# Four banks for score products beside the experts, two for gate and up, and values and gates projected earlier in a slot

### Which function is being tuned?

```python
xn = _layernorm(x, axis=-1)
x = x + L0_attn(xn) + L0_ffn(xn)
xn = _layernorm(x, axis=-1)
x = x + L1_attn(xn) + L1_ffn(xn)
# L0_attn: 16 heads of 16, scores between the heads of one token
scores = jnp.einsum('bshd,bsgd->bshg', q, k) / np.sqrt(D_K)
attn = jax.nn.softmax(scores, axis=-1)
context = jnp.einsum('bshg,bsgd->bshd', attn, v).reshape(B, S, NUM_HEADS * D_K)
# L0_ffn: depth 8, 255 gates, 256 leaves
gate = jax.nn.sigmoid(q_flat @ routers.T)
ret = (_leaf_probs(gate) @ leaf_values).reshape(Bv, Tv, d)
# L1_ffn: eight experts, top 2, and a shared one of twice the width
g = jnp.einsum('nh,ehf->enf', xf, gate_w)
u = jnp.einsum('nh,ehf->enf', xf, up_w)
y = jnp.einsum('enf,efh->enh', jax.nn.silu(g) * u, down_w)
```

### Which lines change?

`WIDE` now holds for every tile, so `max0` and `exp0` always run four units in one pass. The ring beside the experts has four banks, `GU` (banks of gate and up) falls from three to two. `vg0`, the projection of the next tile's values and gates, moves from behind `clow0` to between `max0` and `exp0`. VectorE fills the own rows of the first stack later, and the first stack's four key loads are issued by ScalarE's queue instead of SyncE's.

```diff
--- before.py
+++ after.py
@@ -61,7 +61,7 @@
 ROWS_0 = DK + TG
 QUAD = H * UT
 MX = Q4 * MAXR
-WIDE, NARROW = 4, 2
+WIDE = 4
 ROWS_1 = ROWS + MAXR + OWN
 
 
@@ -76,10 +76,10 @@
 NHS, NHR = 3, 3
 
 
-GU = 3
+GU = 2
 ACC, CTX_BANK = 3, 5
 
-BANKS_ALONE, BANKS_BESIDE, BANKS_LAST, BANKS_END = (4, 5, 6, 7, 0, 1, 2, 3), (5, 6, 7), (4, 6, 7), (4,)
+BANKS_ALONE, BANKS_BESIDE, BANKS_LAST, BANKS_END = (4, 5, 6, 7, 0, 1, 2, 3), (5, 6, 7, 2), (4, 6, 7), (4,)
 
 
 class Steps:
@@ -142,6 +142,7 @@
     tiles, sides = range(CH * chunk, CH * (chunk + 1)), (2 * chunk, 2 * chunk + 1)
     of("max0", i, True)
     of("norm1", i - 3)
+    of("vg0", i + 1)
     of("neg0", i)
     of("exp0", i - 1, True)
     order += [("norm0", 0, j) for j in tiles] * odd
@@ -150,7 +151,6 @@
     of("llow0", i - 1)
     order += [("qk0", 0, u) for u in sides] * even
     of("clow0", i - 2)
-    of("vg0", i + 1)
     of("turn1", i - 3)
     order += [("turn0", 0, j) for j in tiles] * odd
     of("pv0", i - 1)
@@ -275,7 +275,7 @@
              "A": "a_maxed", "NT": "nr_ready", "YT": "y_added", "CT": "cn_done", "O1": "wolow_ready"}
 PER_GROUP = {"A": NU, "NT": G4, "CT": 1}
 
-KEPT = {("G", 0, 0): [0], ("U", 0, 0): [1], ("G", 0, 1): [2], ("D", 0, 0): range(ACC, ACC + KD), ("PV", 0, 0): [CTX_BANK],
+KEPT = {("G", 0, 0): [0], ("U", 0, 0): [1], ("S1", 0, 0): [2], ("D", 0, 0): range(ACC, ACC + KD), ("PV", 0, 0): [CTX_BANK],
         ("PV", LASTG, 0): [CTXQ_BANK[1]], ("CTq", 0, 0): [TURN_BANK[0]]}
 
 
@@ -296,13 +296,6 @@
 
 
 BANK, BANK_BEFORE = share_banks()
-ALONE_SET = frozenset(ALONE)
-
-
-def at_once(kind, n):
-
-    j = n // Q4
-    return WIDE if all((kind, 0, Q4 * j + c) in ALONE_SET for c in range(Q4)) else NARROW
 
 
 def build(nc, x, rows, w_qkv, b_qkv, w_out, b_out0, wq, routersT, leafT, woutT, wout_b, w_kqv, b_kqv, b_cols, w_o,
@@ -558,6 +551,8 @@
                     if n >= 3:
                         sp.wait_ge(s["e0_scored"], Q4 * CH * (n - 2))
                     for side, stack_ in ((0, QS0), (1, KS0)):
+                        if n == 0 and side == 1:
+                            continue
                         sp.wait_ge(s[("q0_stored", "k0_stored")[side]], 16 * (n + 1))
                         for c in range(Q4):
                             sp.dma_start(stack_[buf][32 * c:32 * c + DK, :, :],
@@ -736,8 +731,6 @@
                     to = stack_[buf].rearrange("p j (h t) -> p (j h) t", h=H)
                     V.tensor_copy(to, own[:, :, :].rearrange("p t b -> p (t b)").unsqueeze(1).to_broadcast([P, CH * H, UT])).then_inc(s["own_rows"], 1)
 
-            dve.wait_ge(s["own_ready"], 1)
-            own_rows(0)
             dve.wait_ge(s["x0_loaded"], 16)
             variances(0, 0, CH)
 
@@ -794,6 +787,9 @@
                     dve.wait_ge(s["x1_loaded"], 16)
                     variances(CH, CH, CH)
                 elif kind == "weights0" and n == 1:
+
+                    dve.wait_ge(s["own_ready"], 1)
+                    own_rows(0)
 
                     dve.wait_ge(s["brow_loaded"], 5 * 16)
                     V.tensor_tensor(braw[:, BOUT:BOUT + D], braw[:, BOUT:BOUT + D], braw[:, 4 * D:5 * D], ALU.add).then_inc(s["bsum_ready"], 1)
@@ -951,6 +947,13 @@
                             last = A.activation(XF0[side][:, :, j, b, :].rearrange("p c (t b) -> p c t b", b=Q4), token_order(got[:, b, j, :]),
                                                 ACT.Identity, bias=bcols[:, KD * side + b:KD * side + b + 1])
                     last.then_inc(s["qk_whole"], 1)
+                elif kind == "stack0" and n == 0:
+
+                    act.wait_ge(s["own_rows"], 2)
+                    act.wait_ge(s["k0_stored"], 16)
+                    for c in range(Q4):
+                        act.dma_start(KS0[0][32 * c:32 * c + DK, :, :],
+                                      scr_qk0[0, 1, c].rearrange("j d h b t -> d j (h b t)")).then_inc(stack_0[0], 16)
                 elif kind == "weights0" and n == 1:
 
                     act.wait_ge(s["wv_loaded"], 16)
@@ -1157,7 +1160,7 @@
                           True).then_inc(s["proj_done"], 1)
                 elif kind == "max0":
 
-                    m = at_once(kind, n)
+                    m = WIDE
                     if n % m:
                         continue
                     if n % (CH * Q4) == 0:
```

### Where does the old version spend its time?

The page is one execution under the profiler, slowest core; times in us unless marked ns, Lnnn a source line. Parts: engine busy times, 40 slices in busy tenths (PEclk is TensorE's granted clock), DMA queues, the critical chain, the costliest instruction groups (busy, mean ns, idle before and its releaser), DMA issues.

```text
span 361.6 us, 6734 instructions; the slowest of 8 cores (347.8 to 361.6 us)
## 1 busy us (share of the span) xinstructions
PE 319.1 (88%) x2532; PEld 240.0 (66%) x2532; DVE 212.6 (59%) x447; ACT 165.4 (46%) x316; POOL 118.4 (33%) x211
## 2 busy tenths in 40 slices
PE   0669978899988799999999999998988989898995
PEld 0649978789977787787778888855654444343454
DVE  3844572667657316331688598399675857678013
ACT  2432564355543302331644466334135547674871
POOL 4245440527448222352176653235350000000000
PEclk9998878786978556798999999999999989999999
DMA  6984577653667500052233337971006700000001
GB/s 161 297 189 72 110 149 161 111 110 82 114 160 139 103 13 2 4 118 72 87 88 114 105 116 204 192 266 29 0 2 123 157 2 3 1 2 0 2 2 58
DMA packets 58353, 33.61 MB, mean 93 GB/s; under 512 B 40149, under 2 KB 52058, under 8 KB 57938
## 3 DMA queue, kind: packets, MB, share of 16 engines
q1 hardware_dynamic: 55954, 29.49, 35.2%
q10 hardware_dynamic: 2304, 3.67, 3.9%
q0 software_dynamic: 64, 0.03, 0.1%
HBM read 25.06 MB, written 8.17 MB: 92 GB/s over the span
## 4 chain that ended last, share of the span: by engine, by line
PE 69%; DVE 12%; issue 5%; ACT 5%; DMA 5%; POOL 2%; ACTq 1%; SPq 1%; POOLq 0%
PE PS L1112 35%; PE PS L1197 6%; PE PS L1326 5%; PE PS L1284 5%; PE PS L1170 4%; PE PS L1308 4%; DVE nmp L890 3%; DVE piece L718 3%; DMA scr_c<-piece 2%; PE PS L1208 1%; PE PS L1293 1%; PE PS L1116 1%; ACT piece L1083 1%; DMA piece<-scr_c 1%; DMA scr_qk<-piece 1%
## 5 line engine op out<-in xcount | busy, mean ns | idle before, releaser
L1112 PE MATMUL PS<-xb,piece 128*128 128x512 f32 (+1 forms) x336 | 88.5, 417 | 2.5 <-DVE xb L718 2.1
L1112 PEld LDWEIGHTS PS<-xb,piece 128*128 128x128 f32 x336 | 65.3, 229 | 14.8 <-DVE xb L718 2.5
L890 DVE TENSOR_REDUCE nmp<-PS 128x1 f32<-128x512 f32 (+1 forms) x96 | 53.6, 597 | 27.6 <-PE PS L1287 25.2
L1083 ACT ACTIVATE piece<-PS 128x1024 f32<-128x1024 f32 (+3 forms) x64 | 42.5, 706 | 17.4 <-PE PS L1311 8.8
L1112 PE MATMUL PS<-piece,piece 128*128 128x512 f32 (+1 forms) x216 | 47.9, 369 | 0.0
L705 POOL TENSOR_TENSOR piece<-piece,piece 128x512 fp32r<-128x512 f32 x20 | 30.1, 1503 | 45.6 <-ACT piece L1049 45.6
L1112 PEld LDWEIGHTS PS<-piece,piece 128*128 128x128 f32 x216 | 36.8, 206 | 5.2 <-issue 0.3
L819 DVE TENSOR_REDUCE nm<-PS 128x4 f32<-128x512 f32 x32 | 20.0, 684 | 22.8 <-PE PS L1170 22.8
L1284 PE MATMUL PS<-piece,piece 103*128 103x512 bf16 (+1 forms) x96 | 31.6, 355 | 1.8 <-DVE nmp L890 1.5
L718 DVE TENSOR_TENSOR piece<-piece,piece 128x128 fp32r<-128x128 f32 (+3 forms) x26 | 24.4, 965 | 14.4 <-ACT piece L1022 14.4
L1308 PE MATMUL PS<-piece,piece 103*128 103x512 bf16 (+3 forms) x128 | 29.5, 304 | 1.7 <-ACT piece L1055 0.9
(11 more groups left out here) (158 smaller groups left out, 512.7 us busy)
## 6 DMA issues: line engine op xcount, KB each, us to landing
piece<-in_w_gate SPq DMA_DIRECT2D x10, 256.0 KB, 3.7
piece<-in_w_up SPq DMA_DIRECT2D x10, 256.0 KB, 4.4
piece<-in_w_down SPq DMA_DIRECT2D x10, 256.0 KB, 5.1
scr_qk<-piece SPq DMA_DIRECT2D x8, 256.0 KB, 3.0
piece<-scr_qk SPq DMA_DIRECT2D x32, 64.0 KB, 2.9
piece<-scr_v SPq DMA_DIRECT2D x8, 256.0 KB, 4.0
piece<-scr_cmb ACTq DMA_DIRECT2D x8, 256.0 KB, 3.6
scr_c<-piece ACTq DMA_DIRECT2D x32, 48.0 KB
```

The costliest lines, as they stand in the source:

```text
L890: V.tensor_reduce(nmp[:, hh, i, part:part + 1], PS[:, BANK[event], 0:a_width(i, part)], AX.X, ALU.max).then_inc(s["a_maxed"], 1)
L1083: A.activation(PT[n % 2][:, 2 * p:2 * p + 2, 0:w], PS[:, 2 * p:2 * p + 2, 0:w], ACT.Exp, scale=SCALE).then_inc(s["p_ready"], 1)
L1112: last = M.matmul(to, left(a, k), right(z, k), start=start and n == 0, stop=stop and n + 1 == len(passes))
```

### How fast was the old version?

| what | value |
|---|---|
| median of 3 runs | 362.62 us (362.05 to 366.65) |
| the profiled execution | 363.39 us, span of its slowest core 361.6 us |
| spans of the cores | 347.8 to 361.6 us |
| granted clock | 0.901 on the slowest core, 0.945 on the fastest |
| TensorE busy | 319.1 us (88%) |
| VectorE busy | 212.6 us (59%) |
| ScalarE busy | 165.4 us (46%) |
| GpSimd busy | 118.4 us (33%) |
| chain that ended last | TensorE 69%, VectorE 12%, issue 5%, ScalarE 5%, DMA 5% |

### Did it help?

Faster: a run takes 1.2% less time than it did.

| | before | after |
|---|---|---|
| median, us | 362.49 (4 runs) | 358.21 (4 runs, 355.27 to 359.04) |
| ratio, 95% interval | | 0.9881 [0.9837, 0.9925] |
| span of the slowest core in the profiled execution, us | 361.6 | 353.5 |
| TensorE busy on it, us | 319.1 | 305.0 |
| VectorE busy on it, us | 212.6 | 206.1 |

The change made the kernel 1.2% faster, 4.3 us by the medians. The profiled execution of after is the shortest of its four, 355.27 us, so the difference of the two spans, 8.1 us, shows more than the medians do. The ratios compare only executions in which neither die lagged by over 1% and which took at most 1.5% more than the shortest of their kernel.

What follows compares the result with a forecast made beforehand. The prediction took TensorE as the bound beside the experts, busy all 45.00 us from 127 to 172 us at clock 0.75. It summed 362.6 - 6.5 - 2 - 1 + 1.5 = 354.6 us and predicted 354.5 us, range 346 to 362.

Steps and rivals of the forecast that it cites:

- The passes of four units: Layer 0's score products beside the experts: four units at once save 7.8 us of passes, counted as 6.5 us.
- Gate and up on two banks: Gate and up beside the experts: each gate product waits for the previous gating on VectorE, net 1.5 us lost.
- the prediction's rival: Twenty gate products each wait some 0.6 us; with a longer low clock, 9.5 us lost, 364 us; slower had 0.07.
- a fourth bank for layer 1's maxima: Layer 1's maxima beside the experts: their fourth bank repays part of gate and up's loss, within the net 1.5 us.
- The start: Kernel start: moving VectorE's own-row copies at 5.41 us and splitting stack loads over two queues gives 2 us.
- The projection between maxima and exponents: Layer 0's slots: projecting values and gates there gives the context's round trip more time, 1 us gained.
- faster by over 2%: Whole kernel: the outcome given chance 0.53, against 0.40 for within 2% and 0.07 for slower.

### Why was the prediction right in its direction and too large?

The main cause of the measured 1.2% is the dealing of the banks: put alone into the kernel before, it gave a ratio of 0.9815 [0.9727, 0.9904] in one group of runs and 0.9871 [0.9777, 0.9964] in another, where the whole change gave 0.9864 [0.9796, 0.9933]. It works through passes of four units beside the experts, and it loses part of that again because gate products wait for a bank.

- **The passes of four units: 6.5 us forecast, 5.7 to 7.1 us found.** The forecast said that a pass over four units of score products takes what a pass over two takes, so three passes, 7.8 us, fall away on TensorE, which is never idle there; it took off 1.3 us because a pass must find four banks empty. The 7.8 us are there: from the last tile's first maxima to its context, as many score products kept TensorE busy for 15.7 us before and 7.9 us after. The 1.3 us came out in size by luck: no wait of a pass for a bank shows in that stretch, but a gate product waited 1.3 us there for the gating of an earlier one. With only the start and the projection's place changed, the stretch took 44.38 us with passes of two at a clock of 0.88, and 45.77 us on a core at 0.86; with only the banks changed it took 38.70 us with passes of four, at 0.86. This step held. The Trainium skill's page "TensorE: Matmul & The Clock Gate", section "Why this matters for your kernels", has the rule behind it: products of small contraction that lie in distinct row groups run concurrently. The trace agrees: 32 products in 2.19 us after, 16 in 2.18 us before.

- **Gate and up on two banks: 1.5 us net loss forecast, 3.3 to 4.3 us found.** The step named the right wait, a gate product held by the gating of an earlier one, and made it too small. In the two stretches from the last tile's context to the first attention product the same two pairs of cores, all at full clock there, differ by 2.0 and 1.3 us and by 3.0 and 1.3 us. TensorE waited 7.5 us for the gating on the slowest core, in seven of twenty gate products, where it had waited 0.4 us; the prediction's rival had each of the twenty wait some 0.6 us. The step also let a fourth bank for layer 1's maxima repay part. It did: 2.1 us of TensorE's waits for the reader of those maxima are gone. But beside them came 2.9 us of waits for the gating, and the stretch of those maxima grew from 40.0 to 41.3 us. With the third bank given back to gate and up from the first key product on, and three left to the maxima, it fell to 39.98 us. With passes of two put back and the new banks kept, the kernel took 367.11 us, 5.3 us above the kernel before: without the wide passes the exchange is a loss.

- **The start: 2 us forecast, 0.5 to 0.9 us found at the first maxima, none kept.** The step took VectorE's copies of own rows at 5.41 us for what held up the start. With them out of the way, the statistics of the next two tiles, which stand ahead of the first tiles' low parts in VectorE's list, waited for their load until 10.59 us. The first projection began at 12.54 us instead of 13.25, its 24 products took 5.39 us instead of 4.38, and the first maxima, which wait for the loads of the stacks, began at 27.58 us on the slowest core, where they had begun at 27.50. On average over the cores of each trace they began at 26.9 to 27.3 us in five traces with the new start and at 27.7 to 27.9 us in three with the old one. The stacks' loads were given to two queues, and the eight issues of 3.61 us on one became four of 2.20 and four of 1.78 us side by side. The Trainium skill's page "Trainium Kernel Development and Optimization", section "Key Constraints", says that transfers issued from several queues share the same engines and only the time of issuing is saved. The trace agrees as far as it goes: the last issue ended at 23.7 us instead of 24.7, and on the slowest core the first maxima did not move.

- **The projection between maxima and exponents: 1 us forecast, none found.** From the second tile's maxima to the last tile's, the kernel before took 91.95 us on its slowest core and the changed one 93.21. With only the start and the projection's place changed, one core took 91.14 us; with only the banks changed, 91.37. On average over the cores, the time from the first tile's maxima to the last tile's was 95.6 to 97.0 us in the three traces with the old place and 97.7 to 98.6 us in the five with the new one, so the gain at the start was gone by the last tile. No run moved the projection alone, and why the slots took longer stays open. The start and the projection's place together, without the banks, gave a median of 361.71 us over ten runs against 361.82 us; their ratio of 0.9891 [0.9833, 0.9949] rests on the four shortest.

- **The clock, a term that the sum lacked.** The prediction's rival named a clock that stays low longer. The opposite came: the median granted clock of the cores rose from 0.906 (the kernel before, all cores of eight runs beside the experiments) to 0.93 (all cores of the changed kernel's four runs). In the stretch of the last tile it was 0.78 before and 0.92 after on the slowest cores, and 12.1 us were saved there. The passes' 7.8 us less the new wait of 1.3 us explain 6.5 of these. The rest is the clock, by this estimate from the two traces: the products between the passes ran 15.8 us at the half clock before and 3.9 us after, and six of them take 2.86 us at half clock and 1.39 us at full clock, so about half of the difference, 6 us, was saved. That is one execution each. By the medians the kernel gained 4.3 us, the terms of the change come to 2.4 and 2.8 us by the two pairs of cores, and that the rest is the clock fits but was not tested, as no run took the clock by itself. It isn't tied to one part: the median was 0.927 with only the start and the projection's place changed and 0.922 with only the banks changed. Why either order is granted more stays open.

So the forecast of 354.5 us counted 3 us for two parts that kept nothing and 2 to 3 us too little for the lost bank; the passes came out as counted. The clock, which the sum had at nothing, may have made up part of it, and the time came to 358.2 us, inside the range of 346 to 362 us, though not faster by over 2%, to which the prediction had given the largest chance.

### What carries over to other kernels?

- A bank is paid for where it is taken. Before taking one from a ring of three, look at what frees it: with two banks each product waits for the reader of the last of its kind, and here 0.4 us of such waits became 7.5 us. Look also at what the other ring gains, here 2.1 us of waits for the reader of layer 1's maxima: without the wide passes the exchange cost 5.3 us in the kernel's time.
- Taking an instruction from the head of an engine's list gains only what the next one in the list can use. Look at what that next one waits for, here a load that came at 10.59 us, before counting the gain.
- Compare traces by stretches between the same events and at like clocks. The spans of the two profiles differ by 8.1 us, and in two pairs of cores at like clock the change's own terms come to 2.4 and 2.8 us.

### What was not expected of the hardware?

The score products do not feel TensorE's clock, and the expert products do. In the kernel before, TensorE's busy time on core 6 over a pass of the maxima of four units, a pass of two units, and six expert products twice (columns: stretch, length, busy time, granted clock, DMA):

```profile
77.91:80.17 2.26, 2.26 (x32) 1.00 0.39 86
127.89:130.07 2.18, 2.18 (x18) 0.50 0.01 5
142.71:145.57 2.86, 2.86 (x8) 0.50 0.00 0
193.22:194.61 1.39, 1.39 (x8) 1.00 0.38 130
```

At half clock (0.50, 1.2 GHz) a pass took as long as at full clock (1.00, 2.4 GHz), while the six expert products took twice their time. So a low clock costs the products that run between the passes, and not the passes themselves. The eight cores of the kernel before bear this out: in the last tile's stretch their clocks were 0.75 to 0.96, and the score products took 15.5 to 15.6 us on each.

The granted clock differs from core to core, and the time is that of the slowest. In the profiled execution of the kernel before, core 2 had 0.945 and a span of 347.8 us, and core 6 had 0.901 and 361.6 us, with the same program. That is more than three times what the change gave.
